# Column sums of an image from a GpSimd half-sum instead of from the whole image

**Profile.** The page is one execution under the profiler, slowest core; times in us unless marked ns, Lnnn a source line. Parts: engine busy times, 40 slices in busy tenths (PEclk is TensorE's granted clock), DMA queues, the critical chain, the costliest instruction groups (busy, mean ns, idle before and its releaser), DMA issues.

```text
span 161.6 us, 3904 instructions; the slowest of 8 cores (159.0 to 161.6 us)
## 1 busy us (share of the span) xinstructions
PE 134.3 (83%) x1462; PEld 70.7 (44%) x1462; DVE 116.5 (72%) x264; ACT 74.3 (46%) x117; POOL 95.4 (59%) x173
## 2 busy tenths in 40 slices
PE   0229999999999193999999979999996998699870
PEld 0229994487544040434543443444443343334420
DVE  1656997488999551485999979889987746675741
ACT  4350621544256143453673566458355427124633
POOL 7550950969971995678369959968995940600000
PEclk9999999999999758569999999999999999879998
DMA  4995998970089509950994397379639853000203
GB/s 140 186 330 169 219 209 189 217 161 2 19 179 222 122 7 212 222 106 18 215 220 96 68 220 176 78 174 220 148 90 220 203 167 125 11 0 0 109 20 130
DMA packets 12130, 22.71 MB, mean 141 GB/s; under 512 B 2256, under 2 KB 4560, under 8 KB 12112
## 3 DMA queue, kind: packets, MB, share of 16 engines
q1 hardware_dynamic: 12112, 22.47, 57.3%
HBM read 2.96 MB, written 2.10 MB: 31 GB/s over the span
## 4 chain that ended last, share of the span: by engine, by line
PE 30%; DVE 28%; POOL 14%; issue 11%; ACT 8%; DMA 5%; SPq 1%; DVEq 0%; ACTq 0%; POOLq 0%
PE zps L950 13%; DVE pre L788 7%; PE wps L1039 6%; DMA xin<-x_in 5%; ACT slope L547 5%; DVE wsum L862 4%; PE wps L1028 4%; DVE pre L853 4%; POOL gate L420 3%; POOL hl L398 3%; DVE xin L880 3%; DVE xs L716 2%; DVE xs L724 2%; PE zps L909 2%; POOL gx L386 2%
## 5 line engine op out<-in xcount | busy, mean ns | idle before, releaser
L950 PE MATMUL zps<-rep,whi 128*32 128x512 f16 (+1 forms) x768 | 67.4, 400 | 3.7 <-issue 3.7
L950 PE MATMUL zps<-rep,wlo 128*32 128x512 f16 (+1 forms) x384 | 39.4, 399 | 0.0
L950 PEld LDWEIGHTS zps<-rep,whi 128*32 128x32 f16 (+1 forms) x768 | 21.0, 98 | 32.9 <-issue 15.0
L788 DVE SCALAR_TENSOR_TENSOR pre<-zps,bias,slope 128x1024 f32<-128x1024 f32 (+1 forms) x17 | 20.7, 1217 | 8.3 <-ACT slope L547 8.3
L547 ACT ACTIVATE slope<-zps,slope_b,par 128x1024 f32<-128x1024 f32 (+1 forms) x17 | 19.6, 1150 | 9.7 <-PE zps L950 9.6
L420 POOL TENSOR_TENSOR gate<-gx,colp 128x1024 f32<-128x1024 f32 x8 | 18.9, 2369 | 2.0 <-DVE pre L853 1.3
L398 POOL TENSOR_TENSOR hl<-gx,hl 128x1024 f16<-128x1024 f32 x7 | 14.4, 2064 | 1.4 <-ACT hl L521 0.8
L568 ACT ACTIVATE wps<-wps,small,half_tanh 128x1024 f32<-128x1024 f32 x7 | 8.3, 1179 | 14.6 <-PE wps L1039 12.8
L538 ACT ACTIVATE junk<-gate,small 128x1024 bf16<-128x1024 f32 x8 | 9.2, 1150 | 10.7 <-POOL small L425 10.6
L950 PEld LDWEIGHTS zps<-rep,wlo 128*32 128x32 f16 (+1 forms) x384 | 10.4, 98 | 7.9 <-issue 0.8
L1039 PE MATMUL wps<-wsum,v_blk 128*128 128x512 f32 x28 | 13.7, 613 | 0.0
(11 more groups left out here) (155 smaller groups left out, 231.6 us busy)
## 6 DMA issues: line engine op xcount, KB each, us to landing
rep<-hl SPq DMA_DIRECT2D x64, 136.0 KB, 2.9
rep<-hl SPq DMA_DIRECT2D x32, 131.8 KB, 2.5
rep<-hl SPq DMA_DIRECT2D x32, 127.5 KB, 3.1
xin<-x_in SPq DMA_DIRECT2D x3, 512.0 KB, 8.6
out<-xin SPq DMA_DIRECT2D x3, 512.0 KB, 2.6
xin<-x_in SPq DMA_DIRECT2D x2, 256.0 KB, 3.1
w_cat<-cat_in SPq DMA_DIRECT2D x1, 512.0 KB, 9.6
out<-xin SPq DMA_DIRECT2D x2, 256.0 KB, 2.1
```

Of the source, the lines that this page charges most:

```text
L788: v.scalar_tensor_tensor(pre[k][:, at], zps[k][:, at], col("bias", n.layer, k), slope[k][:, at], ALU.add, ALU.max, accum_out=sums[:, i:i + ...
L950: ins = t.matmul(zps[k][g * CG:(g + 1) * CG, half * HALF:(half + 1) * HALF], w[0:used, la, k, d, :], rows, start=(d == 0 and p == 0), stop ...
```

**Timings so far.**

| | us |
|---|---|
| median of 3 runs (163.59 to 163.84) | 163.81 |
| the profiled execution's own time | 163.59 |
| its span, slowest core (cores 159.0 to 161.6) | 161.6 |
| TensorE busy (matmul) | 134.3 |
| VectorE busy | 116.5 |
| GpSimd busy | 95.4 |
| ScalarE busy | 74.3 |
| weighted sum L862 on VectorE, seven times, mean | 1.469 |

**Reference program.**

```python
gx = x.reshape(bg, cg, h, w)
x_h = jnp.mean(gx, axis=3, keepdims=True)                       # row means
x_w = jnp.mean(gx, axis=2, keepdims=True).transpose(0, 1, 3, 2) # column means
hw = jnp.einsum('oi,bilk->bolk', w_hw[:, :, 0, 0], jnp.concatenate([x_h, x_w], axis=2)) + b_hw[None, :, None, None]
x_h, x_w = (hw[:, :, :h, :], hw[:, :, h:, :])
gate = gx * jax.nn.sigmoid(x_h) * jax.nn.sigmoid(x_w.transpose(0, 1, 3, 2))
...
br1 = _prelu(_conv2d(gx, w_b1, b_b1, padding=1), a_b1) + gx
br2 = _prelu(_conv2d(gx, w_b2, b_b2, padding=2, dilation=2), a_b2) + gx
x2 = jnp.einsum('oi,bihw->bohw', w_cat[:, :, 0, 0], jnp.concatenate([br1, br2], axis=1)) + b_cat[None, :, None, None]
...
weights = jnp.einsum('gc,gchw->ghw', x11, x2) + jnp.einsum('gc,gchw->ghw', x21, x1)
out = gx * jax.nn.sigmoid(weights)[:, None, :, :]
```

**Change tried.** GpSimd adds the second half of each image (rows 16 to 31) to the first half (rows 0 to 15), into one of two new buffers of 512 elements. VectorE's column sums read this buffer and wait for it. In the prologue the additions for images 0 and 1 stand behind the first image's statistics, and that for image 2 behind its low part; in the loop the addition for step n+2 stands between the gate mean of n and the gate columns of n+1.

```diff
+        folded = [sb(f"folded{i}", [P, HALF]) for i in range(2)]
...
+            def fold(n):
+
+                need_x(pool, n)
+                need(pool, "xs", n - 2)
+                g.tensor_tensor(folded[n.parity][:], x_of(n)[:, 0:HALF], x_of(n)[:, HALF:NPIX], ALU.add).then_inc(sem("folded"), 1)
...
-            run_steps([(deviation, 0), (normalise, 0), (half_scale, 0), (deviation, 1), (normalise, 1), (low, 1),
-                       (half_scale, 1), (totals, 0), (gate_columns, 0), (scale_blocks, 0), (gate_mean, 0), (gate_rstd, 0),
-                       (deviation, 2), (half_scale, 2), (normalise, 2), (low, 2), (totals, 1), (gate_columns, 1)],
-                      [(gate_mean, 0), (gate_columns, 1), (deviation, 2), (half_scale, 2), (normalise, 2), (low, 2),
-                       (gate_rstd, 0), (totals, 1)],
+            run_steps([(deviation, 0), (normalise, 0), (half_scale, 0), (fold, 0), (fold, 1), (deviation, 1),
+                       (normalise, 1), (low, 1), (half_scale, 1), (totals, 0), (gate_columns, 0), (scale_blocks, 0), (gate_mean, 0), (gate_rstd, 0),
+                       (deviation, 2), (half_scale, 2), (normalise, 2), (low, 2), (fold, 2), (totals, 1), (gate_columns, 1)],
+                      [(gate_mean, 0), (fold, 2), (gate_columns, 1), (deviation, 2), (half_scale, 2), (normalise, 2),
+                       (low, 2), (gate_rstd, 0), (totals, 1)],
...
             def column_sums(n):
 
-                v.tensor_reduce(xs[n.n % 4][:, H:2 * H], x_of(n)[:].rearrange("p (h w) -> p w h", w=W), AX.X,
+                need(dve, "folded", n)
+                v.tensor_reduce(xs[n.n % 4][:, H:2 * H], folded[n.parity][:].rearrange("p (h w) -> p w h", w=W), AX.X,
                                 ALU.add).then_inc(sem("xs"), 1)
```

**After the run.** The edit cost 1.2% of the run time.

The changed kernel takes 165.44 us (median of 12 runs) and the kernel before 163.52 us beside it on the same chip: a ratio of 1.0115, 95% interval 1.0092 to 1.0138, so it is slower by about 1.9 us. The ratios in this document compare undisturbed runs only.

A forecast was written before the change was run, and what follows sets the result against it. The steady loop was taken as bound by a ring of VectorE, TensorE and ScalarE work, GpSimd close behind. 163.8 - 0.1 (filling) + 0 = 163.7, plus 0.1 for collisions: 163.8 us, range 163.0 to 164.9, 8 in 10.

The forecast's parts named there:

- all collisions together: Whole kernel: 0.1 us added to the forecast sum of 163.7 us for collisions, giving 163.8 us.
- The shorter sums gain nothing in the loop: Loop: column sum halves from 1.96 to 0.98 us; the saving becomes longer waiting before the update at 104.65, gain 0.
- An addition takes 1.19 us and fits into GpSimd's idle 1.66 us, so it costs nothing: Loop, between gate mean and gate columns: 1.19 us addition in 1.66 us idle leaves some 0.4 us, cost 0.
- The additions for images 0 and 1 stand in a time of waiting: Start, before the second normalisation: these additions come while GpSimd waits for statistics.
- The filling gains 0.1 us: Pipeline filling: shorter sum alone brings gate to 47.9; image 2's addition delays it to 48.75 against 48.83, gain 0.1 at most.
- The rival that was named: Images 2 and 6: additions and VectorE's two-tensor sums hold each other, about 0.4 us each, 164.6 us; chance of slower 0.36.

The follow-up runs named there:

- the shorter sums alone: Against the kernel before: no GpSimd addition, VectorE's column sums read only the first half of each image; ratio 0.9985 (0.9950 to 1.0020).
- the additions alone: Against the changed kernel: GpSimd makes all eight additions, VectorE sums whole images without waiting for them; 165.87 against 162.94 us for the kernel before, ratio 1.0175.

**Why the prediction was wrong.**

**The outcome and its cause.** The change costs 1.9 us (ratio 1.0115, 1.0092 to 1.0138), where no change was forecast, in a range that ended at 164.9 us against 165.44 measured. The main cause is collisions between GpSimd and VectorE on their shared access to SBUF: the additions make VectorE's operations with two SBUF inputs wait (1.96 us instead of 1.27, 2.26 instead of 1.23), and shift VectorE's small gate input, `hwin`, into a GpSimd product (1.90 us instead of 0.25). With four of the eight additions cut to 32 elements at the places where they collide, and every wait and the other four additions kept, the kernel is back at a ratio of 1.0014 (0.9975 to 1.0054). The step of the forecast that failed is the price of the additions: each was laid against GpSimd's idle time alone, and all collisions together got 0.1 us. The traces show 0.66 us lost at the start, 0.91 in the filling of the pipeline and 0.68 in the loop.

**"The shorter sums gain nothing in the loop": right.** With the shorter sums alone the ratio was 0.9985 (0.9950 to 1.0020), and the loop's steps were unchanged. The reason was half of the truth. The update behind a sum does wait for the tanh, but the tiny gate input between them also takes up the time: 1.46 us at 104.11, where it takes 0.25 us alone, as it stands until GpSimd's subtraction is through.

**"An addition takes 1.19 us and fits into GpSimd's idle 1.66 us, so it costs nothing": the step that failed.** Its parts were right: it takes 1.28 us undisturbed, and 0.42 to 0.44 us of the idle time are left. But VectorE is at work while GpSimd idles, and the two hold each other up. The addition for image 6 ran from 95.17 to 96.44, and VectorE's sum of the branches, started at 95.57, took 1.96 us instead of 1.27. That alone is hidden by a later wait. But that sum then held GpSimd's gate columns to 0.72 us, the next power met the weighted sum and took 1.72, GpSimd's round took 14.32 us (from the addition at 95.17 to that at 109.49) instead of 13.53 (94.16 to 107.69 before), and the addition for image 7, which would have ended ahead of the next sum of the branches, now met it: 1.84 us. The step from VectorE's gate product of n = 5 to its weighted sum of n = 4, in which that second collision falls, was 7.48 instead of 6.80 us. With the addition for image 6 cut short it was 6.80 again, though that for image 7 was whole. With both additions replaced by a short one and a fill of zeros, which keeps GpSimd busy about as long but reads nothing, the sum beside the fill took 1.27 us and the step 6.80.

**"The additions for images 0 and 1 stand in a time of waiting": right for GpSimd, wrong for the kernel.** VectorE's low part of image 0 comes at that moment, has two SBUF inputs and took 2.25 us in the median core instead of 1.23. The copies of image 0 and all that follows start from it: 0.66 us more in the median core from the first row sums to the first gate product, and 1.0 us more on the cores where the second image came early enough not to delay the low part. With these additions cut short the low part took 1.22 us, and such cores lost 0.4 us instead of 1.0.

**"The filling gains 0.1 us": wrong by 1.0 us, and in both of its terms.** The forecast let the shorter sum alone bring the gate product forward from 48.83 to 47.9. With the shorter sums alone the distance from the weighted sum of n = 0 to that gate product was 6.56 us against 6.57: the gate input, 0.9 us earlier, waited 0.9 us longer for GpSimd's product. Even an undisturbed gate input would have brought less than forecast: in the changed kernel it takes 0.25 us there, yet VectorE's next operation then idles 0.52 us for ScalarE's slope and starts only 0.34 us sooner behind the weighted sum than before. And the place was taken for the only one. The addition for image 2 took 2.26 us and did cost only 0.16 us net, but the column sum of image 3 now waited 1.46 us for its addition, and its gate input missed the gap in front of GpSimd's product, took 1.90 us instead of 0.25 and held the update and the gate product behind it: 1.12 us, of which 0.37 came back later. With the addition for image 3 cut short the step from the gate product of n = 1 to that of n = 2 was 5.84 us instead of 6.97.

**The rival that was named.** Collisions were the forecast's strongest way to a slower end, priced at 0.4 us for image 2 and 0.4 for image 6, 164.6 us in all. The mechanism was right and its places and size weren't: 0.66 at the start, 0.91 around images 2 and 3, 0.68 in the loop, together 2.25 us by the traces, against 1.92 us between the medians of the timed runs. The row that would have shown it stood in the trace before: a gate input of 0.93 us, at 46.63, that ended 0.05 us after the GpSimd product of 45.14, where five of the eight took 0.25 or 0.26.

The Trainium skill, SBUF — State Buffer, section "Who interferes with whom", has this as an exclusive lock held for the whole instruction and not as a sharing of bandwidth. By that rule each addition is to be laid against VectorE's operations at its own place in the timeline; the runs agree, with 1.96 us for a sum that an addition precedes and 1.27 us for one that a fill precedes. The held sum ended 1.09 us behind the addition, nearly its own 1.27 us.

**What stays open.** The differences of 0.6 to 0.7 us of single places are shown by the steps in the traces, not by the timed ratios, whose intervals are as wide. That the start's loss is all from the low part isn't shown: with its additions cut short, 0.4 of 1.0 us remained on the cores whose second image came early, in a kernel that also zeroed two buffers at the start. The fill was tried beside the sum of the branches only; for the additions for images 0, 1 and 3 the cut takes away GpSimd's time together with the reading.

**What to carry to other kernels.**

Before work is moved from VectorE into a gap of GpSimd, list VectorE's operations at that place: those with two SBUF inputs, and `tensor_scalar` operations from SBUF to SBUF such as the one of 64 elements here, can wait until a GpSimd instruction that is under way is through, or hold the next one back. A duration that is longer than that of its siblings and ends just after an instruction of the other engine is a wait in disguise. And a shorter operation brings nothing when the next one only runs into such a wait sooner.

**What was not expected of the hardware.**

A `tensor_scalar` of 64 elements, 0.25 us alone, took 1.90 us in the changed kernel and 2.31 us with the additions alone, standing through a GpSimd product. GpSimd's tiny operations are held likewise: a power of 0.70 us took 1.72. A `tensor_scalar` of one element per partition (line 839 of the changed kernel) was not held: it took 0.27 to 0.28 us, inside a GpSimd operation or not. A `tensor_reduce` of 512 elements (1.01 to 1.11 us in all runs) was never held, nor were VectorE's operations with one PSUM and one SBUF tensor (1.27 to 1.29 us; the one at 47.45 lies wholly inside GpSimd's product of 46.83). A GpSimd fill of 1120 elements, 1.03 us long, overlapped a sum with two SBUF inputs and neither was held.
